# Look-ups of the paired sweeps cut into five parts between the turnings of other blocks, in a PSUM bank of their own

**Profile.** The page is one execution under the profiler, slowest core; times in us unless marked ns, Lnnn a source line. Parts: engine busy times, 40 slices in busy tenths (PEclk is TensorE's granted clock), DMA queues, the critical chain, the costliest instruction groups (busy, mean ns, idle before and its releaser), DMA issues. The chain is left out here.

```text
span 6674.8 us, 93840 instructions
## 1 busy us (share of the span) xinstructions
PE 4703.3 (70%) x25732; PEld 2386.7 (36%) x25732; DVE 4144.2 (62%) x5449; ACT 1050.9 (16%) x2570; POOL 4156.6 (62%) x4319
## 2 busy tenths in 40 slices
PE   4686585777775767765767674667777364999996
PEld 2343242444443334333333342222222252333332
DVE  6888875677755666654666662444444686666665
ACT  0000001000012222222222221111111121222221
POOL 5566544777747756536756533777777136777776
PEclk9888786888867888886888885555555585555555
DMA  5454241444425444424544433545454393444443
GB/s 113 112 153 116 80 107 44 86 87 92 84 66 108 104 96 102 94 61 102 107 98 98 96 73 100 127 115 131 127 130 128 81 303 90 111 111 111 110 111 86
DMA packets 813392, 709.50 MB, mean 106 GB/s; under 512 B 327091, under 2 KB 708038, under 8 KB 809036
## 3 DMA queue, kind: packets, MB, share of 16 engines
q1 hardware_dynamic: 370760, 307.07, 17.7%
q0 software_dynamic: 163392, 179.39, 15.7%
q10 hardware_dynamic: 279092, 221.24, 10.2%
HBM read 458.15 MB, written 248.73 MB: 106 GB/s over the span
## 5 line engine op out<-in xcount | busy, mean ns | idle before, releaser
L1010 POOL DMA_INDIRECT G<-tab_d,idx x2368 | 2295.9, 970 | 1342.0 <-issue 767.7
L1102 DVE TENSOR_SCALAR work<-ps,node_no 125x1024 bf16<-125x1024 int16 x2700 | 1816.6, 740 | 791.1 <-PE ps L1029 788.6
L716 POOL DMA_INDIRECT G<-tab_d,idx x1616 | 1544.0, 955 | 520.3 <-issue 488.6
L1029 PE MATMUL ps<-work,PB 125*64 125x512 bf16 x11250 | 1328.0, 400 | 0.0
L1029 PEld LDWEIGHTS ps<-work,PB 125*64 125x64 bf16 x11250 | 649.9, 116 | 666.9 <-issue 142.8
L1163 ACT ACTIVATE O<-ps 128x512 f32<-128x512 f32 x404 | 241.3, 597 | 3020.8 <-PE ps L1065 2958.9
L813 DVE TENSOR_TENSOR work<-ps,work 76x512 f32<-76x512 f32 (+1 forms) x404 | 276.6, 685 | 624.0 <-PE ps L740 583.6
L1133 DVE TENSOR_TENSOR_SCAN run<-hold,run,ps 128x512 f32<-128x512 bf16 x404 | 513.6, 1271 | 234.0 <-PE ps L1039 198.7
L740 PE MATMUL ps<-ident,G 128*76 128x128 f32 (+1 forms) x1616 | 417.0, 413 | 330.8 <-DMA G<-tab_d,idx 256.2
L1065 PE MATMUL ps<-ident,run 128*128 128x128 f32 x1616 | 355.7, 357 | 406.6 <-DVE run L1133 397.5
L1029 PE MATMUL ps<-work,node_tiles 125*64 125x512 bf16 x4950 | 596.7, 407 | 0.0
(11 more groups left out here) (282 smaller groups left out, 3406.5 us busy)
## 6 DMA issues: line engine op xcount, KB each, us to landing
scan_d<-O ACTq DMA_DIRECT2D x505, 256.0 KB
G<-tab_d,idx POOLq DMA_INDIRECT x3984
work<-spread_d SPq DMA_DIRECT2D x404, 152.0 KB
hold<-hold_d SPq DMA_DIRECT2D x404, 128.0 KB
PC<-norm_d SPq DMA_DIRECT2D x68, 512.0 KB
spread_d<-PC ACTq DMA_DIRECT2D x28, 1152.0 KB
msg_d<-G ACTq DMA_DIRECT2D x202, 128.0 KB, 2.3
G<-msg_d SPq DMA_DIRECT2D x101, 256.0 KB, 7.6
```

Source lines behind the costliest of these rows:

```text
L716: g.indirect_dma_start(G[:, u, c, 0:width], None, table, bass.IndirectOffsetOnAxis(ap=idx[:, u // GRP, q:q + 1], axis=0)).then_inc(gathere ...
L1010: g.indirect_dma_start(GP[:, slot(u), c, h, :], None, table, bass.IndirectOffsetOnAxis(ap=idx[:, u // 2 % 3, q:q + 1], axis=0)).then_inc(g ...
L1029: last = pe.matmul(bank[h * D:(h + 1) * D, :], pieces[:, c * CHUNK + k, t, :], onehot[:, c % OHR, k, h * BLK:(h + 1) * BLK], start=c + k + ...
L1102: ins = v.tensor_scalar(onehot[:, c % OHR, k, :], src_ps.bitcast(I16), node_no[0:NP, n:n + 1], None, ALU.is_equal)
```

**Old kernel.**

- median of three runs: 6679.1 us (6677.42 to 6685.39)
- profiled execution: 6676.5 us, span 6674.8 us
- PE busy: 4703.3 us, 70%
- DVE busy: 4144.2 us, 62%
- GpSimd (POOL) busy: 4156.6 us, 62%
- ACT busy: 1050.9 us, 16%
- look-up matmuls, sweep 1: 72 to 1076 us of the span
- look-up matmuls, sweeps 2 to 4: 1182 to 4006 us of the span

**Task.**

```python
def _gin_aggregate(x, src, dst):                       # layer 1, used twice
    agg = jax.ops.segment_sum(x[src], dst, num_segments=N_NODES)
    return x + agg
...
def rgcn_conv(x, W, root, b, src, dst, etype):         # layer 2, used twice; R = 4 kinds
    H = jnp.einsum('nd,rde->rne', x, W)
    msg = H[etype, src]
    seg = etype * N_NODES + dst
    deg = jax.ops.segment_sum(jnp.ones((src.shape[0],), x.dtype), seg, num_segments=R * N_NODES)
    norm = jnp.where(deg > 0, 1.0 / jnp.maximum(deg, 1.0), 0.0)
    agg = jax.ops.segment_sum(msg * norm[seg][:, None], dst, num_segments=N_NODES)
    return agg + x @ root + b
...
x = x + _L0_gnn_ref(relu(layernorm(x)), ...)           # two of _gin_aggregate
x = x + _L1_gnn_ref(relu(layernorm(x)), ...)           # two of rgcn_conv
x = x + _L2_gnn_ref(relu(layernorm(x)), ...)           # attention over edges
x = x + _L3_gnn_ref(relu(layernorm(x)), ...)           # segment_max over edges
```

**Change tried.** The five parts of a look-up no longer stand in one stretch. With `every` = 4, part 0 is done after the turning back of the look-up block before, and parts 1, 2 and 3 with 4 in the bodies of the three usual blocks that follow, before their turning back; with `every` = 3, part 0 after the look-up block, parts 1 and 2, then 3 and 4, in the two usual blocks. The matchings on DVE are placed by a table likewise: parts 0 and 1 of the next look-up stand in the body of the look-up block, ahead of its sort. All look-ups accumulate in `ps[3]`, which in sweeps 1 and 2 the scan reads in place of `ps[u % 2]`. The wait for a one-hot part becomes a gated one (a wait and a semaphore increment).

```diff
+            made = {3: {2: (0, 1), 0: (2, 3), 1: (4,)}, 4: {3: (0, 1), 0: (2,), 1: (3,), 2: (4,)}}.get(every)
+            used = {3: {2: (0,), 0: (1, 2), 1: (3, 4)}, 4: {3: (0,), 0: (1,), 1: (2,), 2: (3, 4)}}.get(every)
...
+            def parts_at(plan, i, u, left, do):
+
+                away = every - 1 - u % every or every
+                if left >= away:
+                    j = u + away
+                    for c in plan[u % every]:
+                        do(i + j // per, j % per, c)
...
-                    def look_up(i, u):
-
-                        if scale:
+                    def look_up(i, u, c):
+
+                        if c == 0 and scale:
                             gated(pe, sorted_up, group(sorted_up, i, u // every - 1, 0, 1))
-                        else:
-                            gated(pe, scanned, through(scanned, i, u - 1, per))
-                        bank = ps[3] if scale else ps[u % 2]
-                        for c in range(CHUNKS):
-                            wait_for(pe, onehot_up, group(onehot_up, i, u // every, c, CHUNKS))
-                            for k in range(CHUNK):
-                                for t in range(3):
-                                    for h in range(2):
-                                        last = pe.matmul(bank[h * D:(h + 1) * D, :], pieces[:, c * CHUNK + k, t, :],
...
-                            last.then_inc(looked if c < CHUNKS - 1 else found if scale else turned_, 1)
+                        elif c == 0:
+                            gated(pe, scanned, through(scanned, i, u + 1 - every, per))
+                        gated(pe, onehot_up, group(onehot_up, i, u // every, c, CHUNKS))
+                        for k in range(CHUNK):
+                            for t in range(3):
+                                for h in range(2):
+                                    last = pe.matmul(ps[3][h * D:(h + 1) * D, :], pieces[:, c * CHUNK + k, t, :],
...
+                        last.then_inc(looked if c < CHUNKS - 1 else found if scale else turned_, 1)
...
-                        if left:
+                        if left and not is_look(u + 1):
                             turn(i, u + 1)
+                        if not is_look(u):
+                            parts_at(used, i, u, left, look_up)
                         wait_for(pe, scanned, through(scanned, i, u + 1, per))
...
                         last.then_inc(backt, 1)
...
+                        if is_look(u):
+                            parts_at(used, i, u, left, look_up)
...
-                    def match_ahead(i, u, left):
-
-                        r = u % every
-                        if left >= every - 1 - r:
-                            for c in range(r + 1, CHUNKS if r == every - 1 else r + 2):
-                                match(i, u - r + every - 1, c)
-                        if r == every - 1 and left >= every:
-                            j = u + every
-                            match(i + j // per, j % per, 0)
...
                         if look is not None:
-                            match_ahead(i, u, left)
+                            parts_at(made, i, u, left, match)
                         if scale and is_look(u):
                             sort_kinds(i, u)
...
-                        v.tensor_tensor_scan(run[:, u % 2, :], hold[:, u % FLAGS, :], ps[u % 2][:, :],
+                        bank = ps[3] if is_look(u) and not scale else ps[u % 2]
+                        v.tensor_tensor_scan(run[:, u % 2, :], hold[:, u % FLAGS, :], bank[:, :],
...
                         match(0, every - 1, 0)
+                        match(0, every - 1, 1)
```

More of the change, by code:

```diff
@@ L1016, in _ @@
                 def _(pe):
-                    def look_up(i, u):
-                        if scale:
+                    def look_up(i, u, c):
+                        if c == 0 and scale:
                             gated(pe, sorted_up, group(sorted_up, i, u // every - 1, 0, 1))
-                        else:
-                            gated(pe, scanned, through(scanned, i, u - 1, per))
-                        bank = ps[3] if scale else ps[u % 2]
-                        for c in range(CHUNKS):
-                            wait_for(pe, onehot_up, group(onehot_up, i, u // every, c, CHUNKS))
-                            for k in range(CHUNK):
-                                for t in range(3):
-                                    for h in range(2):
-                                        last = pe.matmul(bank[h * D:(h + 1) * D, :], pieces[:, c * CHUNK + k, t, :],
-                                                         onehot[:, c % OHR, k, h * BLK:(h + 1) * BLK],
-                                                         start=c + k + t == 0, stop=c + k + t == CHUNKS + CHUNK)
-                            last.then_inc(looked if c < CHUNKS - 1 else found if scale else turned_, 1)
+                        elif c == 0:
[5 more added lines that the diff above has]
+                                    last = pe.matmul(ps[3][h * D:(h + 1) * D, :], pieces[:, c * CHUNK + k, t, :],
+                                                     onehot[:, c % OHR, k, h * BLK:(h + 1) * BLK],
+                                                     start=c + k + t == 0, stop=c + k + t == CHUNKS + CHUNK)
+                        last.then_inc(looked if c < CHUNKS - 1 else found if scale else turned_, 1)
                     def apply_kinds(i, u):
@@ L1042, in turn @@
                     def turn(i, u):
-                        if is_look(u):
-                            look_up(i, u)
-                            return
                         if scale:
@@ L1066, in body @@
                         last.then_inc(backt, 1)
-                    if look is not None:
-                        pe.wait_ge(split_act, sent[split_act.num] + 3)
+                        if is_look(u):
+                            parts_at(used, i, u, left, look_up)
+                    turn(0, 0)
+                    pe.wait_ge(split_act, sent[split_act.num] + 3)
                     if weights is not None:
                         pe.wait_ge(diag_in, sent[diag_in.num] + 32)
-                    turn(0, 0)
+                    look_up(0, every - 1, 0)
                     all_blocks(pe, body, side.get("tensor"), HALF, per)
```

**Effect.** The kernel now needs 1.7% more time.

The change made the kernel slower: 6794.4 us (median of four runs, 6791.8 to 6794.8) against 6678.3 us, a ratio of 1.017 (95% interval 1.0156 to 1.0185), or +116 us. The forecast was +61 us in a range of 6630 to 6840.

A forecast was written before the change was run, and what follows sets the result against it. Sweep 2 was taken as GpSimd-bound, sweeps 3 and 4 as one 37.9 us chain run 50 times. From 6679 us, +75 us there and -15 us in sweep 1 gave 6740 us, 8 in 10 between 6630 and 6840.

The forecast's parts named there:

- +75 us: Sweeps 3 and 4 together: +1.5 us per period, over 50 periods, makes the kernel slower by 75 us.
- the matching behind the look-up's end: Sweeps 3 and 4: matching of part 1 of the next look-up enters the chain before the sort, +3.4 us per period.
- part 0 leaves the chain: Sweeps 3 and 4: part 0 of the look-up runs in PE's 4.1 us wait for ScalarE, -3.2 us per period.
- sweep 2, bound by GpSimd's issue of gathers: Sweep 2: GpSimd issues gathers back to back, hardly idling beyond 0.3 us gaps, so nothing changes.
- a gain of 15 us: Sweep 1: finer parts remove some of VectorE's 139 us of waits for look-ups, only -15 us.
- The sum of one period of sweeps 3 and 4: Removed and added terms come to about +2 us, less 0.5 for a faster turning: +1.5 us per period.
- the clock of the apply: Sweeps 3 and 4: PE idles over 5 us before the apply, which runs partly at the lower clock, +1.6 us.
- part 2 after 3.6 us of idle time: Sweeps 3 and 4: PE idles about 3.6 us before part 2, which runs partly at the lower clock, +1.5 us.
- The rival that did not come: PE keeps full clock; sweeps 3 and 4 save 1.5 us per period, sweep 1 half its waits: 6545 us; faster 0.3.

**Why the kernel became slower, and what the prediction had right and wrong.**

**The main cause.** In sweeps 3 and 4 the change moved one matching of 3.4 us on VectorE, that of part 1 of the next look-up, between the end of a look-up and the sort of its result. It needs the buffer that the look-up frees last, so it can't start before the look-up's end, and TensorE (PE) waits for the sort before it can go on with the apply, its multiplying of the sorted rows with the four weights. PE idled 5.34 us in place of 2.05, and came to the apply at about half its clock (granted 0.54). With the sort put ahead of that matching, the changed kernel took 6490 us in place of 6794, and 2.8% less than the kernel before. With only that matching set ahead of the sort in the kernel before, it took 6946 us in place of 6680. Both directions agree: the order costs 266 to 304 us, and the rest of the change gains 152 us with the matching ahead of the sort and 190 us with the sort first.

**The direction and the main terms, right.** The prediction was slower by 61 us, measured were 116, inside its range of 6630 to 6840 us. In sweeps 3 and 4 it gave +75 us, and measured were 135. It said that the matching behind the look-up's end would enter the chain with 3.4 us; the sort does begin 3.4 us after the look-up's end. It said that part 0 leaves the chain: it runs in 3.43 us right after the look-up block is turned back, while ScalarE copies and scales. It said that sweep 2, bound by GpSimd's issue of gathers, would not move: it gained 8 us of 865. For sweep 1 it gave a gain of 15 us; 10 were measured, but its reason is not shown: it expected them from VectorE's waits for the look-ups, and these came to 139.3 us before and 141.6 after. One wait of 16.0 us in the latter fell on another step's matmuls on TensorE, so the totals don't tell what the finer parts saved.

**The term that was too small.** The sum of one period of sweeps 3 and 4 was put at +1.5 us and was +2.8 (37.88 to 40.66 us). The mis-sized term is the clock of the apply. The prediction counted the apply after the longer wait as only partly slow, +1.6 us. In the period shown it ran at the lower clock nearly from end to end, 6.58 us in place of 3.67, +2.9 us; over all 50 applies of the two sweeps its busy time rose from 186.8 to 314.7 us, +2.6 us each. With unread matmuls put into PE's wait, and nothing else changed, the apply was back at 3.67 us and the kernel 141 us faster (6653 us). The other slow term, part 2 after 3.6 us of idle time, was put at +1.5 us and took 5.7 us in place of 3.4, +2.3. In that period these two excesses over the prediction come to 2.1 us, 0.8 us more than the miss, so the other terms together erred by that much the other way.

**The rival that did not come.** As the strongest way to a faster kernel (6545 us) the prediction named that PE keeps its full clock through the shorter gaps. The granted clock was 0.54 in the stretch of the apply and 0.58 in that of part 2, so about the lower of the two levels, 1.2 of 2.4 GHz, while parts 3 and 4, which followed part 2 closely, had 1.00. The Trainium skill, "TensorE: Matmul & The Clock Gate", section "Part 1: The HAM clock gate (the "warmup" mystery)", names these two levels and says that the lower one is the idle array's default, released by activity; the trace agrees. The Trainium skill's section "HAM oscillation — how this bites in real kernels" tells of a loop whose short bursts of matmuls start slow every time because of the waits between them. That is what happened here, with waits for VectorE (5.34 us) and ScalarE (3.61 us) in place of its waits for DMA.

**What stays open.** With the parts placed after the turning back in all sweeps the kernel took 6751 us. Sweeps 3 and 4 together fell by 305 us against the changed kernel, though the matching still stood ahead of the sort and PE still idled 6.02 us there; sweep 1 lasted about 263 us longer. From the first sort to the last they took 1766 us, against 1936 in the kernel before and 2071 in the changed one. So the place of the parts is a second way to undo the loss of sweeps 3 and 4. That placing in sweeps 3 and 4 alone, or together with the sort put first, was not tried. Why parts 0 and 1 ran at full speed (3.43 us each) after the slow apply is not shown. How much each of the other removed and added slow starts is worth was read from the timeline and not tested one by one.

**What to carry to other kernels.**

When work is moved ahead on an in-order engine, ask what stands behind it on that engine: a piece that can only start when a result is ready must not stand between that result and its first consumer. When a long stretch is cut into parts, ask for each part whether it falls into a wait: here part 0 did, and parts 1 and 2, set ahead of the turning back, did not. Price an idle gap of TensorE with the lower clock of what follows it. A few matmuls into an unread bank, put into such a gap, show in one run how much of the loss is clock.

**What the runs showed of the hardware that was not expected.**

- The same apply behind the same 5.34 us of idle time took 5.05 to 6.73 us in one and the same kernel; behind 2.05 us it took 3.67 us every time. But in the kernel before, the first apply of sweep 3 and that of sweep 4, behind 2.12 us, took 5.24 and 5.36 us, and others behind the same 2.12 us took 3.67. After 6.02 us of idle time, with the parts placed last, it took 5.36 to 5.81 us, the one shown above 5.51 us at a granted clock of 0.66. So the idle time just ahead of the apply does not by itself tell how long it takes. Two applies of the changed kernel:

```profile
2458.13 6.68 PE L1048 MATMUL ps<-PC,PB 128*128 128x512 f32 x8 [5.34 <-DVE PC L1120]
...
2498.95 5.05 PE L1048 MATMUL ps<-PC,PB 128*128 128x512 f32 x8 [5.34 <-DVE PC L1120]
```

- 4.46 us of unread matmuls between the turning back and the apply fitted into the wait for the sort. The granted clock was 1.00 in them and in the apply behind them, across a rest of 1.05 us, and the whole kernel gained 2.1% (6794 to 6653 us).
